# Latent attention: exponentials and low half taken per key tile instead of per pair of key tiles

## The chip, the cores and the metric

The program runs on one core of a Trainium2 chip. The metric is the device time of one execution in microseconds (us), as the median of repeated runs.

## The reference, cut to what matters

The model is two blocks. Each has an attention and a mixture of experts, on an input of 4 batches x 1024 tokens x 256 channels. The change touches only the attention of the first block's feed-forward part (latent attention: 16 heads of 64, keys and values from a latent of 32):

```python
ckv = x @ Wkva
kv_latent, k_rope = (ckv[:, :, :R], ckv[:, :, R:])
kv = (kv_latent @ Wkvb).reshape(b, t, H, NOPE).transpose(0, 2, 1, 3)
...
q = jnp.concatenate([q_nope, _rope(q_rope)], axis=-1)
k = jnp.concatenate([kv, _rope(k_rope)], axis=-1)
v = jnp.concatenate([kv, jnp.zeros_like(k_rope)], axis=-1)
att = jnp.einsum('bhqd,bhkd->bhqk', q, k) / jnp.sqrt(jnp.float32(D))
mask = jnp.tril(jnp.ones((t, t), dtype=bool))
att = jnp.where(mask, att, jnp.float32(-jnp.inf))
att = jax.nn.softmax(att, axis=-1)
y = jnp.einsum('bhqk,bhkd->bhqd', att, v)
```

## The kernel before

The program is five stages one after the other: windowed attention, latent attention, experts, rope attention, experts. The change is in `latent_attention` (tiles and semaphores named l_).

The work there is cut into **steps** m = 0 to 63, 16 for each batch. A step takes four heads and two query tiles of 128 tokens. Under the causal mask the two tiles have nine key tiles between them. Each of these is a **slot**, and one **unit** of work u = 9m + i, with i = 0 to 8. So there are 576 units. One unit is 128 keys by 4 heads x 128 queries: 512 columns, one bank of the accumulator memory. For each unit

- TensorE computes the scores (`score`, lines L1683 to L1687, into l_s),
- ScalarE takes the exponential rounded to the short format (`exp_high`, L1514, into l_Phi), then the full exponential in place (`exp_full`, L1518, l_s on l_s),
- VectorE subtracts the two (`low`, L1284, into l_Plo),
- TensorE multiplies both parts with the values (`weigh`, L1698, into l_o).

The score buffer is `S2`, two pairs of banks, so four units are in flight. `score(u)` waits until `low(u - 4)` is done (`pe.wait_ge(lowered, u - 3)`). `weigh` runs LAG = 4 slots behind `score`. In the kernel before, ScalarE works on a whole pair s of units (u = 2s and 2s + 1) in one instruction of 1024 columns, when the second of the pair is scored. VectorE takes the two halves of the pair one behind the other. `weigh`'s signal `weighed` frees the Phi and Plo buffers, three pairs each.

Each engine runs its own list in the order written out by the loop `for m, i in steps`. Besides the units, the lists hold for each step:

- the row maxima of a later step: `maximum` on TensorE (L1659, L1663, into l_mx, two banks) and `rowmax` on VectorE (L1271), 9 or 10 per step; `maximum` waits for the `rowmax` of two chunks before,
- `evacuate` on ScalarE (L1526, l_o to l_Osb), two per step, after the last `weigh` of a query tile; the next query tile's first `weigh` waits for it, and around it TensorE scores one unit further ahead (`L.opens`, `L.scores`),
- the next queries (`query` L1611, `query_high` L1500 and L1502, `query_low` L1255), which go through DRAM on SyncE's queue (`swap_query`, `store_query`, `load_query`) and come back as l_QA and l_QB,
- every fourth step two output projections (`out`, L1626, 48 matmuls), and in steps 4 to 15 of each batch but the last the normalisation and the keys of the next batch (VectorE L1215 to L1245, TensorE L1586 to L1598).

SyncE's list for a step is: reciprocals out, `swap_query`, the sums of `evacuate` out (L1170), their copy back, the row maxima (`place_max`, L1113), `store_query` (L1102), sums in, `load_query` (L1120, L1122).

Of the kernel before, what the change touches and what calls it, by code (L numbers as in the profile page):

```python
# [7 lines left out]
F32 = mybir.dt.float32  # L8
BF16 = mybir.dt.bfloat16
F32R = mybir.dt.float32r  # L10
ALU = mybir.AluOpType
ACT = mybir.ActivationFunctionType
# [6 lines left out]
HALF = 512  # L19
# [13 lines left out]
L_HEADS, L_D, LATENT, ROPE = 16, 64, 32, 32  # L33
# [820 lines left out]
class LatentPlan:  # L854
# [7 lines left out]
    UNITS, LAG = 9, 4  # L862
# [110 lines left out]
def latent_attention(nc, sems, X, Ud, ROWSd, ident, identb, causal, eps, W, K, nxt):  # L973
    L = LatentPlan()
    UNITS, LAG = L.UNITS, L.LAG
    with ExitStack() as ctx:
        def sb(name, shape, dt=F32):
            return ctx.enter_context(nc.sbuf_tensor("l_" + name, shape, dt))

        def signal(name):  # L980
            return sems.enter_context(nc.semaphore("l_" + name))
# [19 lines left out]
        Phi, Plo = sb("Phi", [P, 3, 2, 4, P], F32R), sb("Plo", [P, 3, 2, 4, P], F32R)  # L1001
# [16 lines left out]
        S2 = [ctx.enter_context(nc.psum_tensor(f"l_s{i}", [P, 2 * HALF], F32)) for i in range(2)]  # L1018
# [11 lines left out]
        scored, weighed, maxed, reduced = (signal(n) for n in ("scored", "weighed", "maxed", "reduced"))  # L1030
        exped, lowered, evacuated = signal("exped"), signal("lowered"), signal("evacuated")
# [177 lines left out]
        def _(v):  # L1209
            v.memset(V[:, :, :, 0:64].bitcast(F32), 1.0).then_inc(consts, 1)  # L1210
            v.memset(V[:, :, :, 128:192].bitcast(F32), 1.0).then_inc(consts, 1)
            def stats1(b, t):
                if t == 0:
                    v.wait_ge(xload, 16 * b)
                v.bn_stats(st[:, t, :], xb[:, t, :]).then_inc(stat1, 1)  # L1215

            def mean1(b):
                v.wait_ge(stat1, 2 * TT * (b - 1) + TT)
                for t in range(TT):
                    v.bn_aggr(mv[:, t, :], st[:, t, :]).then_inc(stat1, 1)  # L1220

            def normalize(b, t):
                if t == 0:
                    v.wait_ge(rstd_ready, 2 * b - 1)
                v.tensor_scalar(xb[:, t, :], xb[:, t, :], mv[:, t, 0:1], rstd[:, t:t + 1],
                                ALU.subtract, ALU.mult).then_inc(normed, 1)
# [26 lines left out]
            def query_low(n):  # L1253
                v.wait_ge(qact, 2 * n + 2)
                v.tensor_tensor(qs[:, n % 2, 1, 0, :], PJ[:, 0:2 * P], qs[:, n % 2, 0, 0, :].bitcast(F32),  # L1255
                                ALU.subtract).then_inc(freed_v, 1)

            def add_out(quad, t):
                m = 4 * quad
                b = m // 16  # L1260
                row = ub[:, b % 2, L.tile(m, t), :]
                v.wait_ge(filled, L.use["out", (quad, t)] + 1)
                v.tensor_tensor(row, row, bank_of("out", (quad, t))[:, 0:C], ALU.add).then_inc(freed_v, 1)

            def rowmax(number, n, chunk):
                t, h0, h1, k0, k1 = chunk
                at = 4 * t + 4 * (k0 > 0)
                v.wait_ge(maxed, number + 1)
                if number == L.before(n) and n >= 2:
                    v.wait_ge(filled, L.use["max", n - 2] + 1)  # L1270
                v.tensor_reduce(negmax[:, n % 2, at + h0:at + h1], piece_of(number, chunk), AX.X, ALU.max,  # L1271
                                negate=True).then_inc(reduced, 1)

            def join_max(n):
                v.wait_ge(reduced, L.before(n + 1))
                v.tensor_tensor(negmax[:, n % 2, 4:8], negmax[:, n % 2, 4:8], negmax[:, n % 2, 8:12], ALU.min)\
                    .then_inc(joined, 1)

            def low(s):
                v.wait_ge(exped, 2 * s + 2)  # L1280
                if s >= 3:
                    v.wait_ge(weighed, 2 * s - 4)
                for x in range(2):
                    v.tensor_tensor(Plo[:, s % 3, x].rearrange("p h q -> p (h q)"),  # L1284
                                    S2[s % 2][:, x * HALF:(x + 1) * HALF],
                                    Phi[:, s % 3, x].rearrange("p h q -> p (h q)").bitcast(F32), ALU.subtract)\
                        .then_inc(lowered, 1)

            def weights_low(half):
                part = slice(4 * half, 4 * half + 4)  # L1290
                v.wait_ge(weights, KC + half + 1)
                v.tensor_tensor(w2lo[:, part, :].rearrange("p n c -> p (n c)"), S2[half][:, :],
                                w2hi[:, part, :].rearrange("p n c -> p (n c)").bitcast(F32), ALU.subtract)\
                    .then_inc(wlow, 1)

            def invert(c):
                v.wait_ge(sready[c % 2], 16 * (c // 2 + 1))
                if c >= 2:
                    v.wait_ge(rstored[c % 2], 16 * (c // 2))
                v.reciprocal(rsum[:, c % 2, :], sums[:, c % 2, :]).then_inc(inverse, 1)  # L1300
# [6 lines left out]
            for m, i in steps:  # L1307
                u = m * UNITS + i
                if i == 0 and L.is_step(m - 2):
                    invert(m - 2)  # L1310
                if i == 2 and L.asks(m + 3):
                    query_low(m + 3)
                if i in (6, 8) and m % 4 == 2 and m >= 6:
                    add_out((m - 6) // 4, (i - 6) // 2)
                if i == 3 and L.is_step(m + 1):
                    join_max(m + 1)
                for job in L.jobs(m, i):
                    rowmax(*job)
                if m == -1 and i in (3, 4):
                    weights_low(i - 3)  # L1320
                if u % 2 == 0 and 0 < u <= L.STEPS * UNITS:
                    low(u // 2 - 1)
                if L.is_step(m) and m // 16 + 1 < B:
                    b, ls = m // 16 + 1, m % 16
                    if ls == 4 and i >= 1:
                        stats1(b, i - 1)
                    if (ls, i) == (5, 0):
                        mean1(b)
                    at = UNITS * (ls - 5) + i - 3
                    if 0 <= at < TT:  # L1330
                        normalize(b, at)
                    if ls == 7 and i >= 1:
                        stats2(b, i - 1)
                    if (ls, i) == (8, 0):
                        mean2(b)
                    at = UNITS * (ls - 8) + i - 3
                    if 0 <= at < TT:
                        rms(b, at)
                    if (ls, i) == (12, 8):
                        value_low(b)  # L1340
                if m == 52 and i >= 1:
                    nxt.stats_of(v, i - 1)
                if (m, i) == (53, 0):
                    nxt.aggregate(v)
                if m == 54 and i >= 1:
                    nxt.divide(v, i - 1)
# [123 lines left out]
        def _(a):  # L1470
# [36 lines left out]
                    a.wait_ge(mready[n % 2], 32 * (n // 2))  # L1507
                a.activation(mrow[:, n % 2, :], PJ[0:8, 0:P], ACT.Copy).then_inc(freed_a, 1)

            def exp_high(s):  # L1510
                a.wait_ge(scored, 2 * s + 2)
                if s >= 3:
                    a.wait_ge(weighed, 2 * s - 4)
                a.activation(Phi[:, s % 3].rearrange("p u h q -> p (u h q)"), S2[s % 2][:, :], ACT.Exp,  # L1514
                             scale=L_D ** -0.5).then_inc(exped, 1)

            def exp_full(s):
                a.activation(S2[s % 2][:, :], S2[s % 2][:, :], ACT.Exp, scale=L_D ** -0.5).then_inc(exped, 1)  # L1518

            def evacuate(group):  # L1520
                m, t = group // 2, group % 2
# [29 lines left out]
            for m, i in steps:  # L1551
                u = m * UNITS + i
                group = L.evacuated(u)
                if i == 0 and L.is_step(m - 3):
                    outputs_high(m - 3)
                if L.is_step(m) and u % 2 == 1:
                    exp_high(u // 2)
                if group is not None:
                    evacuate(group)
                if L.is_step(m) and u % 2 == 1:  # L1560
                    exp_full(u // 2)
                if i == 1 and L.asks(m + 3):
                    query_high(m + 3)
                if i == 4 and L.is_step(m + 1):
                    max_row(m + 1)
                at = L.piece(m, i)
                if at:
                    piece(*at)
                if L.is_step(m) and m // 16 + 1 < B:
                    b, ls = m // 16 + 1, m % 16  # L1570
                    if (ls, i) in ((12, 7), (13, 7)):
                        keys_high(b, ls - 12)
# [1540 lines left out]
```

## Time and profile before

| what | us |
|---|---|
| median of 3 runs (lowest, highest) | 2580.61 (2579.28, 2582.89) |
| the profiled execution's own time | 2586.34 |
| its span in the trace | 2584.6 |
| latent stage, first to last score | 434.7 to 1478.9 |

The profiled execution lasted 1.7 us more than its span. In the trace an engine's busy time is the union of its instructions. Matmuls are pipelined, so one that is shown with 0.28 us can be followed by the next after 0.12 us; a gap on TensorE is therefore read from the starts. Weight loads are an engine row of their own (PEld). DVE is VectorE, ACT ScalarE, POOL GpSimd, SPq SyncE's queue.

### The profile page before, as it was taken

The page shows a single profiled execution, that of the slowest core. Times are in us where ns is not written, and L with a number is a line of the kernel's source. Part 1 is how long each engine was busy: PE and PEld are TensorE (multiplying, and loading weights), DVE is VectorE, ACT ScalarE, POOL GpSimd, SP SyncE. Part 2 cuts the span into 40 slices and gives each one's busy share as a digit, 9 for nine tenths or more (in the row PEclk, how much of TensorE's full clock was granted, in tenths as well). Part 3 has the DMA queues.
Part 4 walks back from the last instruction along what each step waited for, and adds up shares of the span by engine and source line. Part 5 has one row for each costly group of instructions (what it writes and reads, how often), then busy time and mean ns, then how long its engine had stood idle before and what let it go on. Part 6 is the DMA issues. An engine that isn't in the chain of part 4 may idle for free. (4 is left out here: it accounts for less than half of the span.)

```text
span 2584.6 us, 45266 instructions
## 1 busy us (share of the span) xinstructions
PE 2365.7 (92%) x16756; PEld 1955.3 (76%) x16756; DVE 1812.6 (70%) x3346; ACT 1340.9 (52%) x2031; POOL 930.2 (36%) x1042
## 2 busy tenths in 40 slices
PE   7998867999999999999999879999778888999999
PEld 5777655777777777777777768888667777888887
DVE  6888874787778777877787656666566657666564
ACT  5666543666666676667666643332234443333322
POOL 0323334364546464645444321121346641010000
PEclk8999987999999999999999979999889998999999
DMA  4011104433343334333433152332301113121221
GB/s 143 19 44 53 30 18 138 122 106 102 109 144 108 108 112 144 107 103 106 139 108 109 57 196 60 93 103 74 125 9 35 36 47 120 38 77 46 73 58 42
DMA packets 193179, 223.60 MB, mean 87 GB/s; under 512 B 37160, under 2 KB 156608, under 8 KB 189312
## 3 DMA queue, kind: packets, MB, share of 16 engines
q1 hardware_dynamic: 192960, 220.71, 29.3%
q8 instruction: 134, 2.20, 0.4%
q14 instruction: 85, 0.70, 0.1%
HBM read 150.75 MB, written 55.47 MB: 80 GB/s over the span
## 5 line engine op out<-in xcount | busy, mean ns | idle before, releaser
L1271 DVE TENSOR_REDUCE l_negmax<-l_mx 128x1 f32<-128x512 f32 (+3 forms) x608 | 390.8, 652 | 74.9 <-PE l_mx L1663 74.2
L1284 DVE TENSOR_TENSOR l_Plo<-l_s,l_Phi 128x512 fp32r<-128x512 f32 x576 | 368.8, 682 | 24.0 <-ACT l_s L1518 21.7
L1514 ACT ACTIVATE l_Phi<-l_s 128x1024 fp32r<-128x1024 f32 x288 | 293.7, 1020 | 136.3 <-PE l_s L1687 135.0
L1698 PE MATMUL l_o<-l_Phi,l_V 128*128 128x256 f32 x1152 | 301.6, 284 | 1.2 <-DVE l_Plo L1284 0.8
L1698 PE MATMUL l_o<-l_Plo,l_V 128*128 128x256 f32 x1152 | 299.4, 282 | 0.0
L1663 PE MATMUL l_mx<-l_KK,l_QA 128*128 128x512 f32 (+3 forms) x768 | 278.6, 402 | 20.7 <-DMA l_QB<-l_qd 11.2
L1518 ACT ACTIVATE l_s<-l_s 128x1024 f32<-128x1024 f32 x288 | 294.2, 1021 | 0.0
L2834 ACT ACTIVATE m_hidhi<-m_h 128x512 fp32r<-128x512 f32 x168 | 106.4, 633 | 355.5 <-DVE m_h L2683 355.5
L1685 PE MATMUL l_s<-l_QA,l_KK 128*128 128x512 f32 x576 | 257.6, 447 | 22.0 <-DVE l_Plo L1284 18.5
L1698 PEld LDWEIGHTS l_o<-l_Plo,l_V 128*128 128x128 f32 x1152 | 218.2, 189 | 16.1
L1687 PE MATMUL l_s<-l_QB,l_KL 65*128 65x512 f32 (+1 forms) x576 | 230.1, 399 | 0.0
L1698 PEld LDWEIGHTS l_o<-l_Phi,l_V 128*128 128x128 f32 x1152 | 218.9, 190 | 14.3 <-issue 4.3
L1423 POOL TENSOR_TENSOR l_Osb<-l_Osb,l_R 64x512 f32<-64x512 f32 x128 | 164.4, 1284 | 131.3 <-DMA l_R<-l_rd 125.5
L2687 DVE TENSOR_TENSOR m_hidlo<-m_h,m_hidhi 128x512 fp32r<-128x512 f32 x168 | 122.6, 730 | 105.8 <-ACT m_hidhi L2834 105.8
L2936 PE MATMUL m_a<-m_wdhi,m_hidhi 128*128 128x256 f32 x672 | 194.0, 289 | 0.1
L2936 PE MATMUL m_a<-m_wdhi,m_hidlo 128*128 128x256 f32 x672 | 190.2, 283 | 0.0
L2936 PE MATMUL m_a<-m_wdlo,m_hidhi 128*128 128x256 f32 x672 | 190.0, 283 | 0.0
L1663 PEld LDWEIGHTS l_mx<-l_KK,l_QA 128*128 128x128 f32 x768 | 141.2, 198 | 43.7 <-DMA l_QB<-l_qd 21.5
L2840 ACT ACTIVATE m_sg<-m_g 128x512 f32<-128x512 f32 x168 | 99.5, 592 | 124.3 <-PE m_g L2923 124.1
L1685 PEld LDWEIGHTS l_s<-l_QA,l_KK 128*128 128x128 f32 x576 | 110.8, 192 | 58.7 <-DVE l_Plo L1284 49.9
L1407 POOL TENSOR_TENSOR l_rp<-l_rp,next_store 128x256 f32<-128x256 f32 x64 | 47.1, 737 | 298.6 <-DMA l_rps<-l_rp 298.0
L2675 DVE TENSOR_TENSOR m_sg<-m_sg,m_spread 128x512 f32<-128x512 f32 x124 | 89.3, 720 | 78.4 <-ACT m_sg L2840 71.7
(473 smaller groups left out, 6370.1 us busy)
## 6 DMA issues: line engine op xcount, KB each, us to landing
l_qd<-l_qs SPq DMA_DIRECT2D x256, 128.0 KB, 2.3
l_QA<-l_qd SPq DMA_DIRECT2D x64, 512.0 KB, 3.6
l_QB<-l_qd SPq DMA_DIRECT2D x64, 256.0 KB, 4.4
l_R<-l_rd SPq DMA_DIRECT2D x128, 128.0 KB, 2.9
m_spread<-m_combs SPq DMA_DIRECT2D x62, 256.0 KB, 5.2
m_spread<-m_combs SPq DMA_DIRECT2D x124, 128.0 KB, 4.9
xs<-next_store SPq DMA_DIRECT2D x32, 256.0 KB, 2.0
l_rps<-l_rp SPq DMA_DIRECT2D x128, 64.0 KB, 1.9
```

The lines of the kernel that those rows point to most:

```text
L1271: v.tensor_reduce(negmax[:, n % 2, at + h0:at + h1], piece_of(number, chunk), AX.X, ALU.max, negate=True).then_inc(reduced, 1)
L1284: v.tensor_tensor(Plo[:, s % 3, x].rearrange("p h q -> p (h q)"), S2[s % 2][:, x * HALF:(x + 1) * HALF], Phi[:, s % 3, x].rearrange("p h q ...
L1423: g.tensor_tensor(Osb[rows, r % 3, :, 0:2 * P], Osb[rows, r % 3, :, odd * 2 * P:(odd + 1) * 2 * P], R[rows, r % 2], ALU.mult).then_inc(nor ...
L1514: a.activation(Phi[:, s % 3].rearrange("p u h q -> p (u h q)"), S2[s % 2][:, :], ACT.Exp, scale=L_D ** -0.5).then_inc(exped, 1)
L1518: a.activation(S2[s % 2][:, :], S2[s % 2][:, :], ACT.Exp, scale=L_D ** -0.5).then_inc(exped, 1)
L1663: mm = pe.matmul(bank[:, h - h0, :], QA[:, n % 4, h, t, :], KK[:, b % 2, k0 * P:k1 * P], start=not diagonal, stop=(h == h1 - 1), skip_grou ...
L1685: pe.matmul(bank, KK[:, b % 2, k * P:(k + 1) * P], QA[:, m % 4, :, t, :], start=not diagonal, stop=False, skip_group_check=diagonal)
L1687: pe.matmul(bank, KL[rows, b % 2, k * P:(k + 1) * P], QB[rows, m % 4, :, t, :], start=False, stop=True, skip_group_check=diagonal).then_in ...
L1698: mm = pe.matmul(O[:, odd * 2 * P:(odd + 1) * 2 * P].rearrange("p (j q) -> p j q", j=2), V[:, b % 2, k, 64 - 64 * odd:192 - 64 * odd], src ...
L2687: v.tensor_tensor(hidlo[:, n % 3, :], h[:, n % 2, :], hidhi[:, n % 3, :].bitcast(F32), ALU.subtract).then_inc(low, 1)
L2834: a.activation(hidhi[:, n % 3, :], h[:, n % 2, :], ACT.Copy).then_inc(high, 1)
L2936: mm = pe.matmul(acc[q // 2][:, (q % 2) * C:(q % 2 + 1) * C], x[:, n % 3, q * P:(q + 1) * P], w[:, j, :], start=(j == 0 and q % 2 == 0 and ...
```

## The change

Both exponentials and the subtraction are issued for each unit of 512 columns. ScalarE waits for one more score and not for two. VectorE's subtraction waits for the second exponential of its own unit. The reuse of a Phi or Plo slot is counted in units as well (`weighed` at u - 5, from the seventh unit on). Buffers, TensorE's list, SyncE's and GpSimd's list are as before.

```diff
-            def low(s):
-                v.wait_ge(exped, 2 * s + 2)
-                if s >= 3:
-                    v.wait_ge(weighed, 2 * s - 4)
-                for x in range(2):
-                    v.tensor_tensor(Plo[:, s % 3, x].rearrange("p h q -> p (h q)"),
-                                    S2[s % 2][:, x * HALF:(x + 1) * HALF],
-                                    Phi[:, s % 3, x].rearrange("p h q -> p (h q)").bitcast(F32), ALU.subtract)\
-                        .then_inc(lowered, 1)
+            def low(u):
+                s, x = u // 2, u % 2
+                v.wait_ge(exped, 2 * u + 2)
+                if u >= 6:
+                    v.wait_ge(weighed, u - 5)
+                v.tensor_tensor(Plo[:, s % 3, x].rearrange("p h q -> p (h q)"), S2[s % 2][:, x * HALF:(x + 1) * HALF],
+                                Phi[:, s % 3, x].rearrange("p h q -> p (h q)").bitcast(F32), ALU.subtract)\
+                    .then_inc(lowered, 1)
...
-                if u % 2 == 0 and 0 < u <= L.STEPS * UNITS:
-                    low(u // 2 - 1)
+                if 0 < u <= L.STEPS * UNITS:
+                    low(u - 1)
...
-            def exp_high(s):
-                a.wait_ge(scored, 2 * s + 2)
-                if s >= 3:
-                    a.wait_ge(weighed, 2 * s - 4)
-                a.activation(Phi[:, s % 3].rearrange("p u h q -> p (u h q)"), S2[s % 2][:, :], ACT.Exp,
+            def scores_of(u):
+                return S2[u // 2 % 2][:, u % 2 * HALF:(u % 2 + 1) * HALF]
+
+            def exp_high(u):
+                a.wait_ge(scored, u + 1)
+                if u >= 6:
+                    a.wait_ge(weighed, u - 5)
+                a.activation(Phi[:, u // 2 % 3, u % 2].rearrange("p h q -> p (h q)"), scores_of(u), ACT.Exp,
                              scale=L_D ** -0.5).then_inc(exped, 1)
 
-            def exp_full(s):
-                a.activation(S2[s % 2][:, :], S2[s % 2][:, :], ACT.Exp, scale=L_D ** -0.5).then_inc(exped, 1)
+            def exp_full(u):
+                a.activation(scores_of(u), scores_of(u), ACT.Exp, scale=L_D ** -0.5).then_inc(exped, 1)
...
-                if L.is_step(m) and u % 2 == 1:
-                    exp_high(u // 2)
+                if L.is_step(m):
+                    exp_high(u)
                 if group is not None:
                     evacuate(group)
-                if L.is_step(m) and u % 2 == 1:
-                    exp_full(u // 2)
+                if L.is_step(m):
+                    exp_full(u)
```

ScalarE's list in step 2, from the query copies of slot 1 on, in the kernel before. L1514 and L1518 are the two exponentials, L1526 the evacuations of l_o, L1508 the row of maxima:

```order
L1500 ACTIVATE l_rp<-l_pj 128x256
L1502 ACTIVATE l_qs<-l_pj 128x256
L1514 ACTIVATE l_Phi<-l_s 128x1024
L1526 ACTIVATE l_Osb<-l_o 128x512
L1518 ACTIVATE l_s<-l_s 128x1024
L1526 ACTIVATE l_Osb<-l_o 128x512
L1508 ACTIVATE l_mrow<-l_pj 8x128
L1514 ACTIVATE l_Phi<-l_s 128x1024
L1518 ACTIVATE l_s<-l_s 128x1024
```

The same place in the changed kernel, where the exponentials are L1516 and L1520, the evacuation L1528 and the row of maxima L1507:

```order
L1499 ACTIVATE l_rp<-l_pj 128x256
L1501 ACTIVATE l_qs<-l_pj 128x256
L1516 ACTIVATE l_Phi<-l_s 128x512
L1520 ACTIVATE l_s<-l_s 128x512
L1516 ACTIVATE l_Phi<-l_s 128x512
L1528 ACTIVATE l_Osb<-l_o 128x512
L1520 ACTIVATE l_s<-l_s 128x512
L1516 ACTIVATE l_Phi<-l_s 128x512
L1528 ACTIVATE l_Osb<-l_o 128x512
L1520 ACTIVATE l_s<-l_s 128x512
L1507 ACTIVATE l_mrow<-l_pj 8x128
```

Every slot now has its two exponentials. The second evacuation stood ahead of the next pair and now has the first exponential of its own slot ahead of it.

VectorE's list in step 1, from slot 2 on, before. L1255 is the low half of a query, L1271 a row maximum, L1276 joins maxima, L1284 is the subtraction:

```order
L1255 TENSOR_TENSOR l_qs<-l_pj,l_qs 128x256
L1271 TENSOR_REDUCE l_negmax<-l_mx 128x4
L1276 TENSOR_TENSOR l_negmax<-l_negmax 128x4
L1271 TENSOR_REDUCE l_negmax<-l_mx 128x1
L1284 TENSOR_TENSOR l_Plo<-l_s,l_Phi 128x512 x2
L1271 TENSOR_REDUCE l_negmax<-l_mx 128x1 x2
L1284 TENSOR_TENSOR l_Plo<-l_s,l_Phi 128x512 x2
```

And in the changed kernel:

```order
L1255 TENSOR_TENSOR l_qs<-l_pj,l_qs 128x256
L1271 TENSOR_REDUCE l_negmax<-l_mx 128x4
L1284 TENSOR_TENSOR l_Plo<-l_s,l_Phi 128x512
L1276 TENSOR_TENSOR l_negmax<-l_negmax 128x4
L1271 TENSOR_REDUCE l_negmax<-l_mx 128x1
L1284 TENSOR_TENSOR l_Plo<-l_s,l_Phi 128x512
L1271 TENSOR_REDUCE l_negmax<-l_mx 128x1
L1284 TENSOR_TENSOR l_Plo<-l_s,l_Phi 128x512
```

The subtractions stood in twos behind every second row maximum. They now stand singly, one in each slot: the first half of a pair moved up by one slot, the second half stayed.

## Rows read from the trace of the kernel before

**Rows 1.** The page: TensorE's and other engines' busy time over the span.
```profile
PE 2365.7 (92%) x16756; PEld 1955.3 (76%) x16756; DVE 1812.6 (70%) x3346; ACT 1340.9 (52%) x2031; POOL 930.2 (36%) x1042
```

**Rows 2.** Windows: stage, steps 21, 24, 29; busy PE, PEld, DVE, ACT, POOL; clock.
```profile
434.70:1478.90 1044.20, 999.53 (x6043) 803.65 (x6042) 810.09 (x1565) 716.98 (x977) 518.67 (x578) 1.00 0.39 112
780.64:795.37 14.73, 14.16 (x85) 11.07 (x83) 14.26 (x38) 10.80 (x15) 9.54 (x12) 1.00 0.41 119
...
830.31:845.58 15.27, 14.08 (x85) 11.19 (x83) 14.48 (x38) 11.15 (x16) 8.89 (x11) 1.00 0.47 128
...
914.52:928.67 14.15, 13.95 (x83) 11.09 (x82) 12.46 (x24) 10.25 (x15) 10.06 (x11) 1.00 0.44 125
```

**Rows 3.** Waits of matmuls and weight loads in the latent stage: total us, times, longest.
```profile
PE l_s L1685 <- DVE l_Plo L1284: 18.5, 57, 1.0
PE l_mx L1663 <- DMA l_QB<-l_qd: 11.2, 13, 2.2
PE l_s L1683 <- DVE l_Plo L1284: 5.1, 10, 0.9
PE l_mx L1659 <- DVE l_negmax L1271: 3.8, 4, 1.6
PE l_s L1685 <- ACT l_Osb L1526: 1.9, 6, 0.3
...
PEld l_s L1685 <- DVE l_Plo L1284: 49.9, 83, 1.2
PEld l_mx L1659 <- DVE l_negmax L1271: 31.3, 99, 2.0
PEld l_mx L1663 <- DMA l_QB<-l_qd: 21.5, 26, 2.6
PEld l_s L1683 <- DVE l_Plo L1284: 8.5, 15, 1.1
```

**Rows 4.** Timeline in step 25: ScalarE, VectorE, TensorE around a wait (start, us).
```profile
843.32 1.03 ACT L1518 ACTIVATE l_s<-l_s 128x1024 f32<-128x1024 f32 x1
...
845.67 0.83 DVE L1245 TENSOR_SCALAR next_rows<-next_store,next_rstd 128x256 f32<-128x256 f32 x1
846.42 0.68 DVE L1271 TENSOR_REDUCE l_negmax<-l_mx 128x2 f32<-128x512 f32 x1
847.02 1.27 DVE L1284 TENSOR_TENSOR l_Plo<-l_s,l_Phi 128x512 fp32r<-128x512 f32 x2
...
846.47 0.28 PE L1698 MATMUL l_o<-l_Plo,l_V 128*128 128x256 f32 x1
847.75 0.50 PE L1685 MATMUL l_s<-l_QA,l_KK 128*128 128x512 f32 x1 [0.99 <-DVE l_Plo L1284]
```

**Rows 5.** Timeline of TensorE: one slot without a wait, score to score.
```profile
914.17 0.28 PE L1698 MATMUL l_o<-l_Plo,l_V 128*128 128x256 f32 x1
914.29 0.40 PE L1685 MATMUL l_s<-l_QA,l_KK 128*128 128x512 f32 x1
...
915.59 0.40 PE L1685 MATMUL l_s<-l_QA,l_KK 128*128 128x512 f32 x1
```

**Rows 6.** Groups by line and form in the latent stage: ScalarE and VectorE.
```profile
L1514 ACT ACTIVATE l_Phi<-l_s 128x1024 fp32r<-128x1024 f32 x288 | 293.7, 1020 | 136.3 <-PE l_s L1687 135.0
...
L1284 DVE TENSOR_TENSOR l_Plo<-l_s,l_Phi 128x512 fp32r<-128x512 f32 x576 | 368.8, 682 | 24.0 <-ACT l_s L1518 21.7 <-PE l_o L1698 0.9
```

**Rows 7.** Timeline of ScalarE: instructions back to back, 1024 and 512 columns wide.
```profile
899.96 1.02 ACT L1514 ACTIVATE l_Phi<-l_s 128x1024 fp32r<-128x1024 f32 x1
900.86 1.03 ACT L1518 ACTIVATE l_s<-l_s 128x1024 f32<-128x1024 f32 x1
...
912.36 0.60 ACT L1526 ACTIVATE l_Osb<-l_o 128x512 f32<-128x512 f32 x1
912.85 1.02 ACT L1518 ACTIVATE l_s<-l_s 128x1024 f32<-128x1024 f32 x1
```

**Rows 8.** Waits of SyncE's queue in the latent stage: total us, times, longest.
```profile
SPq L1170 <- ACT l_Osb L1526: 135.2, 63, 5.0
```

## The prediction

> **What bounds the kernel now.** I read the page first. TensorE is shown busy for 92% of the span, VectorE for 70%, ScalarE for 52% [rows 1]. The reader is to see that TensorE carries the program. The windows of the latent stage say the same: it lasts 1044.2 us, with TensorE at 999.5, VectorE at 810 and ScalarE at 717, at the full granted clock of 1.00 [rows 2]. But TensorE's busy time covers up holes, since a matmul shown with 0.28 us lets the next one start after 0.12 [rows 5]. A slot in which it waits for nothing takes 1.30 us from score to score [rows 5].
>
> So I read the waits of matmuls and of weight loads next [rows 3]. In this stage TensorE waits for four things: a score for VectorE's subtraction (L1685 and L1683 on l_Plo), a maximum for a row maximum two chunks back (L1659 on l_negmax), the first maximum of a step for the queries from DRAM (l_QB), and almost never ScalarE's evacuation (1.9 us). The first is the largest and is the one that this change touches.
>
> **How late the subtraction is, and why.** The buffer holds four units. Score u waits for the subtraction of u - 4. Without waits it has four slots less the time of one score, some 5.2 - 0.5 = 4.7 us. Where TensorE scores one unit ahead it has a slot less, 3.4 us. The first unit of a pair now waits one slot for the second (1.3), then for 0.90 until the second exponential starts [rows 7], its 1.02 [rows 6, 7] and 0.68 for the subtraction [rows 6]: 3.9 us. The second unit takes 0.90 + 1.02 + 0.60 + 0.68 = 3.2. To both is added what VectorE has queued ahead. The first is thus over 3.4, and every place where TensorE runs ahead with the wrong parity waits. One such wait is in [rows 4]. The second exponential of the pair is over at 843.32 + 1.03 = 844.35. The two subtractions start at 847.02 only, behind the normalisation of the next batch and a row maximum. The first is done at about 847.7, and the score starts at 847.75.
>
> **The change part by part.**
>
> *The subtraction's waits go.* Per unit the way is one 512-column exponential, the start of the next (0.49), that one's end (0.60) and 0.68, in all 1.8 us instead of 3.9 and 3.2. The 0.49 and the 0.60 are those of a 512-column copy of the same engine, L1526 [rows 7]; I take them for the exponential too, since at 1024 columns half of 1.02 would be below and 1.02 is a sure ceiling. Even 1.8 plus two queued VectorE instructions (1.3) is 3.1, under 3.4. So I let this wait go altogether. Its size has two ends: matmuls show 18.5 + 5.1 = 23.6 us, weight loads 49.9 + 8.5 = 58.4 us in 98 waits [rows 3]. The first is short, because it counts from the shown end of a pipelined matmul. In [rows 4] the next matmul was due at 846.47 + 0.12 = 846.59 and came at 847.75, which is 1.16 lost where the row says 0.99. With 0.17 more for each of 98 waits it is 23.6 + 16.7 = **40 us**.
>
> *VectorE's list becomes even.* Its work is the same 576 subtractions of 0.68 us [rows 6]. The first half of each pair moves up one slot, so a row maximum never stands behind two subtractions. The waits of l_mx for l_negmax are 3.8 us by matmuls and 31.3 by weight loads [rows 3]; the ends are no gain and 35. Near the matmuls' figure, since the row maxima are as many as before, I take **3 us**.
>
> *ScalarE's instructions double.* By the timeline an instruction of 1024 columns lets the next start after 0.90 us, one of 512 after 0.49 [rows 7]. A pair then costs 4 x 0.49 - 2 x 0.90 = 0.16 us more, 288 pairs 46 us. ScalarE is at 717 of 1044 us [rows 2] and goes to some 763 of 1017, 75%. What hides it is that idle time, of which 135 us stand right ahead of the exponentials, waiting for scores [rows 6]. I cost it at nothing; uncovered it would cost up to 46. The Trainium skill (ScalarE: Activation LUTs, What ACT_TABLE_LOAD costs) gives 186 ns + 0.833 ns a column with 93 ns of overlap, which makes 0.52 and 0.95 us and 54 us for the stage. Its Perfetto Trace Analysis (Optimizing Scalar/DVE Operations) holds that grouping pays where the engine is saturated, and breaking up where it is not but causes bubbles elsewhere; by the first this change would be a loss, by the second a gain.
>
> *Part is given back to the queries.* In 26 of 64 steps the first maximum already waits for l_QB, 21.5 us by weight loads, 11.2 by matmuls [rows 3]. That load stands in SyncE's queue behind the stores of the evacuated sums, for which the queue waits 135 us, in nearly every step [rows 8]. Behind them it takes fixed DMA times that a faster TensorE does not shorten. The gain is 40 / 64 = 0.63 us a step; in 26 steps that is 16 us. The evacuation itself comes earlier when slots are faster, and it stands behind a shorter exponential, so I take half, and 2 us for steps that begin to wait: **10 us back**. Bounds: nothing, and 0.63 x 64 = 40.
>
> *Part is kept by VectorE.* Where the next batch is prepared, VectorE is busy 14.26 of 14.73 us and 14.48 of 15.27 (steps 21 and 24); in step 29 without that work it is 12.46 of 14.15 [rows 2]. Some 12 steps (four in each of three batches) are like the first two and cannot give more than the 0.47 and 0.79 left. I take 0.5 us each off the gain: **6 us back**.
>
> **Sum.** -40 - 3 + 10 + 6 = -27 us, all in the latent stage, which goes from 1044 to about 1017 us. The profiled execution took 2586.3 us, with a span of 2584.6, so a profile like it would show about 2559. The median of the runs shown is 2580.6, 5.7 below that execution; from it the change gives 2553.6, or **2554 us**.
>
> **Rivals.**
>
> 1. *The score waits go and the rest with them.* The queries are in time and the row maxima as well: -40, and up to -10 more by the l_negmax rows and the 1.9 us of the evacuation, 2531 to 2541. For it: the evacuation comes behind an exponential half as long. Against it: 26 steps wait for queries already. Chance 0.10.
> 2. *Most is given back.* The queries take 0.63 us in two steps of three (27 us) and VectorE another 6, so that 5 to 14 us are left: 2567 to 2575. For it: SyncE's chain of DMAs has a fixed length and is the next thing late. Chance 0.12.
> 3. *No change that can be measured,* that is within 0.2% or 5 us: 2576 to 2586. The waits for l_Plo would turn out to be VectorE's whole load and not the order in it, as [rows 4] would allow: the exponentials were done 2.7 us before. Against it: step 29 waits for nothing of that and VectorE has 1.7 us free. Chance 0.08.
> 4. *Slower.* The second evacuation of even slots now has an exponential ahead of it that first waits for its own score. ScalarE takes its list in order, so behind that wait stand the evacuation, the query copies and the row of maxima, and for them wait TensorE's next query tile and SyncE's queue. If the half of the 128 evacuations that had none ahead come 0.49 us later each and nothing covers it, that is 64 x 0.49 = 31 us, less what the score waits give. It decides from the point where an evacuation comes later than the two scores and the maximum that TensorE does ahead, about 0.9 us; now it waits 1.9 us in all [rows 3]. It would need the 31 and ScalarE's uncovered 46 us to pass the 43 won: with all of the 46 it is 34 us slower, 2615, with half of it 11, 2592. Chance 0.07.
>
> **How the numbers follow.** The forecast's own case, a gain of 14 to 40 us, has 0.63; the likeliest value is 2554. The range of 8 in 10 reaches from 2538 (score waits gone, 3 us for the row maxima, nothing back) to 2575 (most given back); outside lie rivals 3 and 4 and half of rival 1. Faster by over 0.2%, about what a measurement of this kernel can tell: 0.63 + 0.10 + 0.12 = 0.85. The same: 0.08. Slower: 0.07.
>
> **What the changed kernel's profile would show.** Right: the waits of L1685 and L1683 for l_Plo nearly gone (under 10 us by weight loads); 1152 exponentials of 512 columns of about 0.6 us; ScalarE's busy time in the stage between 740 and 780; the wait for l_QB grown to 30 to 40 us by weight loads; steps 21 and 24 not under 14.3 us. Wrong, if waits for l_Plo stay with ScalarE's second exponential as their cause, if l_o or l_s waits for l_Osb reach 10 us, or if the wait for l_negmax grows: then the subtractions in odd slots hold up the row maxima. A lower granted clock in the stage would make every term wrong; now it is 1.00 throughout.

## The result, and the profile after

| | median us | runs | ratio to before (95% interval) |
|---|---|---|---|
| before | 2585.2 (2576.98 to 2594.26) | 20 | |
| changed | 2575.64 (2564.71 to 2585.57) | 20 | 0.9968 (0.9957 to 0.9979) |

The change makes the kernel 0.32% faster, some 8 us, where 27 were forecast. (The two medians are 9.6 us apart; the ratio is used from here on.) The direction was right, the size was not. The time lies just outside the range (2575.64 against 2575). That it is outside at all has to do with the base: the prediction counted from 2580.6 us, the median of three runs, and the 20 runs here have 2585.2. A gain of 8 us from 2580.6 would have been 2572, inside the range and far from its likeliest value. The single profiled execution has a span of 2571.1 us, 13.5 below that of before. It is among the quicker ones of a kernel whose runs lie 21 us apart, so the sizes below are taken from the ratios, and the trace is read for places. In the trace the latent stage is 15.7 us shorter (1044.2 to 1028.5).

The waits of TensorE's matmuls and weight loads in the latent stage of the changed kernel, as in [rows 3] (total us, times, longest; L1687 is the score, L1661 and L1665 the maximum, L1700 the product):

```profile
PE l_mx L1665 <- DMA l_QB<-l_qd: 30.0, 30, 2.1
PE l_mx L1661 <- DVE l_negmax L1271: 3.9, 7, 1.0
PE l_o L1700 <- ACT l_Osb L1528: 1.7, 3, 0.8
PE l_mx L1665 <- DVE l_negmax L1271: 1.0, 2, 0.6
...
PEld l_mx L1661 <- DVE l_negmax L1271: 52.2, 165, 1.4
PEld l_mx L1665 <- DMA l_QB<-l_qd: 47.8, 39, 2.5
...
PEld l_o L1700 <- DVE l_Plo L1284: 7.1, 15, 1.2
PEld l_s L1687 <- DVE l_Plo L1284: 5.9, 12, 0.8
```

The scores' wait for VectorE's subtraction is nearly gone: 58.4 us of weight loads became 5.9, and no matmul row of it is left. In its place stands the wait for the queries from DRAM. It went from 11.2 to 30.0 us by matmuls, and from 26 to 39 of 64 steps by weight loads.

ScalarE and VectorE in the same stage, by line and form, as in [rows 6]:

```profile
L1520 ACT ACTIVATE l_s<-l_s 128x512 f32<-128x512 f32 x576 | 341.3, 592 | 0.0
L1516 ACT ACTIVATE l_Phi<-l_s 128x512 fp32r<-128x512 f32 x576 | 339.1, 589 | 106.1 <-PE l_s L1689 104.3
...
L1284 DVE TENSOR_TENSOR l_Plo<-l_s,l_Phi 128x512 fp32r<-128x512 f32 x576 | 391.4, 680 | 12.6 <-ACT l_s L1520 11.6
```

The windows of the changed kernel: steps 21, 24 and 29, step 30, and the stage (busy us of PE, PEld, DVE, ACT, POOL, then the granted clock), as in [rows 2]:

```profile
769.92:784.46 14.54, 13.71 (x85) 11.17 (x83) 13.97 (x37) 11.14 (x25) 9.12 (x11) 1.00 0.43 120
818.15:832.89 14.74, 14.12 (x84) 11.13 (x83) 14.67 (x40) 11.50 (x25) 9.22 (x11) 1.00 0.43 119
...
900.95:914.63 13.68, 13.68 (x84) 11.20 (x82) 11.91 (x23) 11.35 (x24) 9.68 (x11) 1.00 0.44 120
914.63:935.61 20.98, 19.41 (x129) 16.58 (x127) 12.66 (x24) 13.11 (x27) 12.21 (x12) 1.00 0.51 140
434.50:1463.00 1028.50, 989.74 (x6039) 805.63 (x6038) 798.63 (x1564) 754.92 (x1552) 518.33 (x577) 0.99 0.40 114
```

Step 29 went from 14.15 to 13.68 us and TensorE is shown with no gap in it. Step 21 went from 14.73 to 14.54 and step 24 from 15.27 to 14.74. VectorE is busy for 13.97 and 14.67 us of them. The stage's granted clock is shown as 0.99 and was 1.00. In stretches of 100 us it is 0.98 from 434, 0.98 from 1134 and 0.97 from 1334; before, it was 0.95 from 434 and 1.00 in the others. By these figures some 2 us more of full clock were lost, which explains little of the 19 us that are missing.

Now one wait for the queries in full, one of the longer ones. In step 29 ScalarE evacuates, and SyncE's queue takes up what stands behind it. The timelines of ScalarE, SyncE and TensorE in the changed kernel (start, duration):

```profile
907.83 0.60 ACT L1528 ACTIVATE l_Osb<-l_o 128x512 f32<-128x512 f32 x1
908.32 0.59 ACT L1520 ACTIVATE l_s<-l_s 128x512 f32<-128x512 f32 x1
908.84 0.59 ACT L1516 ACTIVATE l_Phi<-l_s 128x512 fp32r<-128x512 f32 x1
...
905.67 1.15 SPq L1094 DMA_DIRECT2D l_rps<-l_rp  x2
908.45 0.66 SPq L1170 DMA_DIRECT2D l_sd<-l_Osb  x1
909.15 0.60 SPq L1171 DMA_DIRECT2D l_sd<-l_Osb  x1
909.85 1.13 SPq L1177 DMA_DIRECT2D l_R<-l_rd  x2
911.07 1.35 SPq L1113 DMA_DIRECT2D l_QB<-l_mrow  x2
912.54 1.82 SPq L1102 DMA_DIRECT2D l_qd<-l_qs  x4
914.46 0.40 SPq L1187 DMA_DIRECT2D l_sums<-l_sd  x1
916.29 0.34 SPq L1120 DMA_DIRECT2D l_QA<-l_qd  x1
916.68 1.36 SPq L1122 DMA_DIRECT2D l_QB<-l_qd  x1
918.09 0.59 SPq L1086 DMA_DIRECT2D l_KK<-l_KK  x1
...
920.36 0.40 PE L1689 MATMUL l_s<-l_QB,l_KL 128*128 128x512 f32 x1
922.33 0.47 PE L1665 MATMUL l_mx<-l_KK,l_QA 128*128 128x512 f32 x1 [1.57 <-DMA l_QB<-l_qd]
```

The evacuation ends at 908.43 and the queue, idle since 906.8, goes on at once. Twelve DMAs and one wait for landed stores later it issues the load of l_QB, at 916.68. In the trace that load landed at 921.87, 13.4 us after the end of the evacuation. TensorE goes on at 922.33, after 13.9 us; without its wait of 1.57 the maximum would have come after 12.3. So the queries are late by 1.1 us. The rest of this wait is not theirs, though the profile puts all of it down to l_QB. The step whose maximum this is begins a batch, so it also waits for that batch's keys (l_KK, issued at 918.09), and these landed at 922.24. That happens in three steps only.

In the other steps the chain is about as long. From the end of the second evacuation to the landing of l_QB it takes a median of 13.1 us in the changed kernel and 13.1 in the kernel before (steps 4 to 63; means 13.3 and 13.3). A faster TensorE does not shorten it. What became shorter is the time until TensorE asks for the queries. For three steps of every four the medians of that time, less the wait, were 13.3, 13.4 and 14.0 us before and are 12.4, 12.6 and 12.9 now. For the fourth, whose time holds the two output projections, it is about 18 in both, and there the chain is hardly ever late. Note the two copies into l_R, 1.13 us: they stand behind the evacuation's wait though they need nothing of it.

### The profile page after: what moved, and what is told of

The parts are those of the page before. It is cut to its first block and busy times, and to the rows that moved or that the text cites. A ratio compares the mean times of both kernels' runs of the same rounds, so it can differ in the third digit from the quotient of the medians.

```text
span 2571.1 us, 46412 instructions
## 1 busy us (share of the span) xinstructions
PE 2352.5 (91%) x16756; PEld 1955.7 (76%) x16756; DVE 1802.2 (70%) x3346; ACT 1378.4 (54%) x2607; POOL 931.2 (36%) x1042
## 5 line engine op out<-in xcount | busy, mean ns | idle before, releaser
L1271 DVE TENSOR_REDUCE l_negmax<-l_mx 128x1 f32<-128x512 f32 (+3 forms) x608 | 393.2, 652 | 69.0 <-PE l_mx L1665 66.0
L1284 DVE TENSOR_TENSOR l_Plo<-l_s,l_Phi 128x512 fp32r<-128x512 f32 x576 | 391.4, 680 | 12.6 <-ACT l_s L1520 11.6
L1516 ACT ACTIVATE l_Phi<-l_s 128x512 fp32r<-128x512 f32 x576 | 339.1, 589 | 106.1 <-PE l_s L1689 104.3
L1520 ACT ACTIVATE l_s<-l_s 128x512 f32<-128x512 f32 x576 | 341.3, 592 | 0.0
L1665 PE MATMUL l_mx<-l_KK,l_QA 128*128 128x512 f32 (+3 forms) x768 | 281.5, 406 | 42.8 <-DMA l_QB<-l_qd 30.0
L1700 PE MATMUL l_o<-l_Phi,l_V 128*128 128x256 f32 x1152 | 302.1, 284 | 1.7 <-ACT l_Osb L1528 1.7
L1700 PE MATMUL l_o<-l_Plo,l_V 128*128 128x256 f32 x1152 | 299.7, 282 | 0.0
L1687 PE MATMUL l_s<-l_QA,l_KK 128*128 128x512 f32 x576 | 250.8, 435 | 0.7 <-DMA l_QB<-l_mrow 0.4
L1700 PEld LDWEIGHTS l_o<-l_Phi,l_V 128*128 128x128 f32 x1152 | 219.5, 191 | 17.1 <-DVE l_Plo L1284 7.1
L1700 PEld LDWEIGHTS l_o<-l_Plo,l_V 128*128 128x128 f32 x1152 | 218.4, 190 | 15.7
L1665 PEld LDWEIGHTS l_mx<-l_KK,l_QA 128*128 128x128 f32 x768 | 141.8, 198 | 71.2 <-DMA l_QB<-l_qd 47.8
L2685 DVE TENSOR_TENSOR m_h<-m_u,m_sg 128x512 f32<-128x512 f32 x168 | 116.0, 691 | 39.6 <-PE m_u L2925 17.4
```

Of the source, the lines that this page charges most:

```text
L1516: a.activation(Phi[:, u // 2 % 3, u % 2].rearrange("p h q -> p (h q)"), scores_of(u), ACT.Exp, scale=L_D ** -0.5).then_inc(exped, 1)
L1520: a.activation(scores_of(u), scores_of(u), ACT.Exp, scale=L_D ** -0.5).then_inc(exped, 1)
L1665: mm = pe.matmul(bank[:, h - h0, :], QA[:, n % 4, h, t, :], KK[:, b % 2, k0 * P:k1 * P], start=not diagonal, stop=(h == h1 - 1), skip_grou ...
L1687: pe.matmul(bank, KK[:, b % 2, k * P:(k + 1) * P], QA[:, m % 4, :, t, :], start=not diagonal, stop=False, skip_group_check=diagonal)
L1700: mm = pe.matmul(O[:, odd * 2 * P:(odd + 1) * 2 * P].rearrange("p (j q) -> p j q", j=2), V[:, b % 2, k, 64 - 64 * odd:192 - 64 * odd], src ...
L2685: v.tensor_tensor(h[:, n % 2, :], Ub[n % 2][:, :], sg[:, n % 2, :], ALU.mult).then_inc(mul, 1)
```

## The experiments

Two theories stood against each other. **Queries:** the finer exponentials do what was forecast, but the DMA chain from the evacuation to the queries has a fixed length and takes most of it back. **Load:** the doubled work of ScalarE's list and VectorE's full list took it back, and the waits only show up elsewhere. All times are against runs of the kernel before on the same chip. The changed kernel was not run again beside them, so it is compared through its ratio of 0.9968. Three of the ten kernels are edits of the kernel before, so that each cut of the chain is measured with and without the finer exponentials, and two have only a part of the change. A difference of two ratios is good to some 0.2%, or 5 us.

**1. The maximum waits for l_QA alone.** It never reads l_QB.

```diff
-                    .then_inc(qready[d % 4], 16)
+                    .then_inc(qbready[d % 4], 16)
...
-                    pe.wait_ge(qready[n % 4], 32 * (n // 4 + 1))
+                    pe.wait_ge(qready[n % 4], 16 * (n // 4 + 1))
...
                 if u % UNITS == 0:
+                    pe.wait_ge(qbready[m % 4], 16 * (m // 4 + 1))
                     pe.wait_ge(mready[m % 2], 32 * (m // 2 + 1))
```

> Changed kernel, but the first maximum of a step waits for l_QA alone; l_QB's 64 rows get a semaphore of their own, for which the step's first score waits. Queries theory (the gain of the finer exponentials was given back because the DMA chain from the evacuation to the queries has a fixed length): l_QA lands some 1.2 us ahead of l_QB, so most of the 30.0 us of matmul waits for the queries goes (under 10 left), and the time is 15 to 25 us under the changed kernel's, ratio to before 0.987 to 0.991. Load theory (ScalarE's and VectorE's own work took the gain back): the wait goes, others take its place, and the ratio stays at 0.995 to 0.998.

Measured: 2545.9 us, ratio 0.9869 (0.9848 to 0.9889), 26 us under the changed kernel by the ratios. The matmul waits for the queries are 4.2 us. This is as the queries theory has it. Under the load theory the time would have stayed, with other waits in place of the one removed. Some other waits did grow (the output projection's for GpSimd from 0.8 to 10.0 us by matmuls, those for l_negmax from 4.9 to 9.9), but the time fell all the same.

**2. The copies into l_R ahead of the stores of the sums.**

```diff
+                if L.is_step(r):
+                    sp.wait_ge(rstored[r % 2], 16 * (r // 2 + 1))
+                    if r >= 2:
+                        sp.wait_ge(normal, 2 * (r - 1))
+                    for odd in range(2):
+                        sp.dma_start(R[64 * odd:64 * odd + 64, r % 2].rearrange("p t q -> p (t q)"),
+                                     RD[r % 2, odd].partition_broadcast(64)).then_inc(rready[r % 2], 16)
                 if L.is_step(c):
                     sp.wait_ge(evacuated, 2 * c + 2)
...
-                if L.is_step(r):
-                    sp.wait_ge(rstored[r % 2], 16 * (r // 2 + 1))
```

> Changed kernel, but in SyncE's list the two copies of the reciprocals into l_R stand ahead of the stores of the evacuated sums, where the queue idles anyway, and not behind them. Nothing else differs. Queries theory: the chain from the evacuation to the queries is 1.13 us shorter in each step, the matmuls' wait for the queries falls from 30.0 to about 8 us, and the ratio to before is 0.986 to 0.991. Load theory: 0.995 to 0.998, with l_negmax or l_Osb waits grown by what the queries' lost.

Measured: 2551.47 us, ratio 0.9882 (0.9866 to 0.9899). The queries' wait is 12.5 us by matmuls, where 8 were expected. From the evacuation to the landing of l_QB it is now a median of 12.1 us and not 13.1. The queue's waits moved with it. With the copies first, they are (total us, times, longest; L1158 stores the reciprocals, L1171 is the copy into l_R, L1177 now the store of the sums):

```profile
SPq L1158 <- DVE l_rsum L1299: 90.9, 38, 7.3
SPq L1171 <- DMA l_rd<-l_rsum: 37.1, 26, 4.5
SPq L1113 <- ACT l_mrow L1507: 29.6, 56, 6.1
SPq L1177 <- ACT l_Osb L1528: 29.1, 52, 2.5
```

In the changed kernel the queue waited 148.4 us for the evacuation; here it waits 29.1. It waits earlier in its list instead, for the reciprocals: 90.9 us (55.9 before this edit) and 37.1. Behind the evacuation it now also waits for the row of maxima (L1113), 29.6 us in 56 steps.

**3. The same reordering on the kernel before.**

> The kernel before with the same reordering of SyncE's list. Queries theory: before, the queries cost at most the 11.2 us of matmul waits, so 5 to 11 us are won, ratio 0.996 to 0.998, and the finer exponentials are then worth 15 to 25 us on top where they were worth 8. Load theory: the difference between with and without finer exponentials stays at 8 us.

Measured: 2576.97 us, ratio 0.998 (0.9969 to 0.9991). The cut that is worth 22 us with finer exponentials (0.9968 to 0.9882) is worth 5 without them.

**4. Only the exponentials by unit, the subtractions in twos.**

```diff
-                v.wait_ge(exped, 2 * u + 2)
+                v.wait_ge(exped, 4 * s + 4)
...
-                if 0 < u <= L.STEPS * UNITS:
-                    low(u - 1)
+                if u % 2 == 0 and 0 < u <= L.STEPS * UNITS:
+                    low(u - 2)
+                    low(u - 1)
```

> Changed kernel, but VectorE's two subtractions of a pair stand together again behind the pair's last exponential; only the exponentials are by unit. Queries theory: waits of scores for l_Plo are between the two kernels (58.4 and 5.9 us by weight loads), some 30, since the row maxima stand behind two subtractions again; ratio 0.997 to 1.000. Load theory: ScalarE's added work without VectorE's evenness makes it slower than before, 1.002 or more.

Measured: 2577.54 us, ratio 0.9986 (0.9975 to 0.9997). The ratio is in the queries theory's range, and the load theory's slower kernel did not come. But the waits were expected to be halved and are not. The weight loads' waits of this kernel (L1688 and L1686 are the score):

```profile
PEld l_s L1688 <- DVE l_Plo L1284: 47.0, 69, 1.8
...
PEld l_mx L1662 <- DVE l_negmax L1271: 30.5, 98, 1.9
PEld l_mx L1666 <- DMA l_QB<-l_qd: 21.9, 23, 3.8
PEld l_s L1686 <- DVE l_Plo L1284: 7.0, 15, 0.9
```

54.0 us of score waits, against 58.4 before. Exponentials by unit alone remove almost none; VectorE's list has to change with them. Here even the first half of a pair is subtracted only after the pair's last exponential, so this kernel can't tell whether what counts is that the first half is subtracted earlier or that it stands by itself.

**5. Both cuts together, on the changed kernel.**

> Changed kernel with both cuts of the queries' chain: l_QA's own semaphore and the copies into l_R ahead of the stores of the sums. Queries theory: alone they left 4.2 and 12.5 us of matmul waits for the queries, together none; the ratio to before is 0.983 to 0.987, and what is left are waits for l_negmax. If something else bound once the queries are in time, it stays at the better of the two, 0.987.

Measured: 2541.83 us, ratio 0.9838 (0.9823 to 0.9854), the fastest kernel here, 1.6% under the kernel before. Its waits in the latent stage (L1663 and L1667 are the maximum, which now waits for l_QA):

```profile
PE l_pj L1630 <- POOL l_Ylo L1430: 9.0, 2, 5.1
PE l_mx L1663 <- DVE l_negmax L1273: 6.9, 10, 1.2
...
PE l_mx L1667 <- DMA l_QA<-l_qd: 3.7, 4, 2.0
PE l_mx L1667 <- DVE l_negmax L1273: 2.6, 5, 0.8
...
PEld l_mx L1663 <- DVE l_negmax L1273: 58.2, 168, 1.5
```

The ratio is as expected. The queries are down to 3.7 us, not to nothing. What is late next is VectorE's row maxima (6.9 and 2.6 us), as expected, and twice the output projection for GpSimd (9.0), which was not. Steps 21 and 24 and the stage, in windows:

```profile
436.00:1439.00 1003.00, 984.43 (x6042) 804.51 (x6040) 799.12 (x1564) 756.75 (x1553) 519.52 (x579) 1.00 0.40 117
763.35:777.71 14.36, 13.89 (x84) 11.11 (x83) 14.36 (x37) 12.03 (x26) 9.53 (x11) 1.00 0.37 101
811.81:826.69 14.88, 14.59 (x84) 11.05 (x83) 14.81 (x39) 11.97 (x26) 9.19 (x10) 1.00 0.47 137
```

In step 21 VectorE is busy 14.36 of 14.36 us, in step 24 14.81 of 14.88, so little more can be won in them.

**6. l_QA's own semaphore on the kernel before,** the edit of experiment 1.

> The kernel before with l_QA's own semaphore. Queries theory: the 11.2 us of matmul waits for the queries go in part, ratio 0.995 to 0.998, against 0.9869 with the same cut on the changed kernel; the finer exponentials are then worth 20 to 28 us. Load theory: the cut would win the same on both, some 26 us (0.990).

Measured: 2574.4 us, ratio 0.9967 (0.9955 to 0.9979): worth 9 us there and 26 with finer exponentials.

**7. The evacuation ahead of the first exponential of its slot.**

```diff
-                if L.is_step(m):
-                    exp_high(u)
                 if group is not None:
                     evacuate(group)
+                if L.is_step(m):
+                    exp_high(u)
```

> Changed kernel, but ScalarE's evacuation stands ahead of the first exponential of its slot, not behind it. The evacuation starts the queries' chain. If the 0.48 us of the exponential ahead of it delays it, the queue's wait for the evacuation (148.4 us in 64 steps) and the matmuls' wait for the queries (30.0) fall, and the time is 3 to 12 us under the changed kernel's, ratio 0.992 to 0.996. If the exponential is over before the last product, as the order of TensorE's list suggests (score, maximum, product), nothing changes or the later exponential costs 1 to 5 us: 0.997 to 0.999.

Measured: 2586.1 us, ratio 1.0014 (1.000 to 1.0028), 12 us over the changed kernel. Neither expectation holds: it is worse, not the same. Its ScalarE waits in the stage, whose profiled execution (2575.6 us) was the fastest of its 12 runs:

```profile
ACT l_Osb L1528 <- PE l_o L1700: 131.7, 87, 4.5
ACT l_Phi L1516 <- PE l_s L1689: 61.4, 32, 3.4
```

The evacuation waits for its product 131.7 us instead of 46.4, and now the exponential stands behind that wait. The evacuations got no earlier: the queue still waits 149.1 us for them, against 148.4. The chain from the evacuation to the landing of l_QB has a median of 13.0 us here, and the queries' wait is 31.0 us by matmuls against 30.0. So the order of the change, exponential first, does not delay the evacuation. Since the trace is that of an unusually short run, where the other 10 us go was not seen.

**8. Both cuts and 96 more exponentials.**

```diff
+                if u % 6 == 0:
+                    a.activation(Plo[:, u // 2 % 3, u % 2].rearrange("p h q -> p (h q)"), scores_of(u), ACT.Exp,
+                                 scale=L_D ** -0.5)
                 a.activation(Phi[:, u // 2 % 3, u % 2].rearrange("p h q -> p (h q)"), scores_of(u), ACT.Exp,
```

> Changed kernel with both cuts, and one more 512-column exponential ahead of the first one in every sixth unit, written to the Plo slot of that unit, which is overwritten afterwards: 96 x 0.48 = 46 us more work on ScalarE, as much as the split was estimated to add. If the split's work on ScalarE costs nothing on the way, the time is that of the kernel with both cuts within 5 us. If ScalarE's load is a part of what was given back, it is 10 us slower or more.

Measured: 2543.55 us, ratio 0.9842 (0.9827 to 0.9858), against 2541.83 and 0.9838 without them. By instruction starts 46 us were added; ScalarE's busy time in the stage rose by 38 us (756.75 to 795.04). That moves nothing that can be measured, even in the fastest kernel.

**9. Both cuts on the kernel before.**

> The kernel before with both cuts of the queries' chain. Alone they won 0.20% and 0.33% on it. Queries theory: they can't win more than the 11.2 us of matmul waits for the queries, so the ratio is 0.994 to 0.997; against 0.9838 with the finer exponentials these are then worth 26 to 33 us, what the prediction took for the score waits before anything is given back (40 + 3, less VectorE's 6). If the cuts act by something other than the queries, the ratio comes near 0.987.

Measured: 2570.39 us, ratio 0.9954 (0.9942 to 0.9967). Against 0.9838 the finer exponentials are worth 30 us here, within the 26 to 33 expected. The waits of this kernel's scores by matmuls, which they remove (L1688 and L1686 are the score):

```profile
PE l_s L1688 <- DVE l_Plo L1286: 24.3, 70, 1.4
PE l_s L1686 <- DVE l_Plo L1286: 5.5, 8, 1.2
```

**10. Both cuts, exponentials by unit, subtractions in twos.**

> Both cuts with exponentials by unit, but VectorE's two subtractions together again behind the pair. If VectorE's evenness is what removes the score waits, the ratio is that of the kernel before with both cuts within 4 us, 0.993 to 0.997. If the earlier exponentials bring it by themselves, it is near 0.984 to 0.987.

Measured: 2566.28 us, ratio 0.993 (0.9917 to 0.9944), 6 us under experiment 9 by the ratios, 4 by the medians. The rest of the way to 0.9838, 24 us, comes when VectorE subtracts each half as soon as its own exponentials are done. As in experiment 4, being earlier and standing singly are not told apart.

## Why the prediction was right or wrong

The runs make a table of what each part is worth. Ratio to before, and us of 2582:

| | exponentials by pair | by unit | the finer ones are worth |
|---|---|---|---|
| SyncE's list as it was | 1 | 0.9968 | 8 us |
| l_R first | 0.998 | 0.9882 | 25 us |
| l_QA's own semaphore | 0.9967 | 0.9869 | 25 us |
| both | 0.9954 | 0.9838 | 30 us |

- **The step that failed is "part is given back to the queries".** It took 10 us, half of 26 steps x 0.63 us, and 2 for others. The last row of the table says what the queries cost: 12 us before (1 to 0.9954) and 34 us with the finer exponentials (0.9968 to 0.9838). So 22 us were given back, good to some 6 us; the matmuls' waits for the queries grew by 18.8 (11.2 to 30.0). The mechanism was the one named, with its place; its size was a bit more than double. The reason for halving was that the evacuation itself would come earlier. It does, but so does its deadline. From slot 3 of one step, where the evacuation is, to slot 3 of the next, where the first maximum needs the queries, it is nine slots, a whole step. The chain of 13.1 us stayed, and the time for it fell from 13.3 to 14.0 us to 12.4 to 12.9 in three steps of four. So it is late in 39 of 64 steps by weight loads and not in 26, and steps that were in time by less than the gain became late. The prediction took the chain's length as fixed but never added it up. The average step would not have helped, since 15.9 us were forecast and the chain has 13.1: the steps without output projections had to be looked at by themselves.
- **"The subtraction's waits go", 40 us:** right in kind, 58.4 us of weight-load waits became 5.9. In size, with the chain out of the way, all that the finer exponentials do is worth 30 us, where 40 + 3 - 6 = 37 were forecast without the give-back. That is 7 us less, which a difference of two ratios, good to 5 us, hardly tells. The matmuls' own rows in experiment 9 show 29.8 us; the 16.7 us added to them in the prediction were not seen to come back.
- **Why they go** is borne out for the first half of each pair. In the trace of the kernel before, all 67 matmul waits of a score for l_Plo are for the subtraction of a first half, as the prediction had it. From the start of a unit's score to the end of its subtraction it took a median of 6.3 us for first halves and takes 4.4, which is 1.9 less where 2.1 were forecast (3.9 to 1.8). For second halves it is 5.2 and 4.9, 0.3 less where 1.4 were forecast. But exponentials by unit do not bring this by themselves. In experiment 4 a first half still takes 6.3, and that kernel is worth 4 us (0.9986), the one of experiment 10 6. The other 24 us need VectorE's list changed as well. [rows 4] hints at it: there the exponentials had been ready for 2.7 us, and the two subtractions stood behind other work (two pieces of the normalisation and two row maxima; the prediction named one). The change moves a first half up by one slot and also ends its standing together with the second. Which of the two counts is open: the kernel before with its two subtractions in two successive slots was not tried.
- **"VectorE's list becomes even", 3 us off l_negmax:** wrong sign. The weight loads' waits for it rose from 31.3 to 52.2 us, the matmuls' from 3.8 to 4.9. The prediction had named this as a sign of being wrong: the subtractions in odd slots would hold up the row maxima. The runs support that reading. In all six kernels with subtractions in twos, the faster ones too, these waits are 27 to 31 us, in all six with single ones 44 to 58. In the trace of the whole stage they stayed at about 32 us behind odd units' scores and rose from 8 to 29 behind even ones, where the row maximum now stands behind a subtraction.
- **"ScalarE's instructions double", nothing:** right. Its busy time in the stage went from 717 to 755 us (763 was the forecast), one exponential lasts 0.59 us, and the next instruction starts 0.48 us after the start of a first exponential and 0.52 after that of a second (medians of the trace; 908.32 to 908.84 is one of the latter). Experiment 8 adds 38 us of busy time to it for nothing. From the figures of the Trainium skill (ScalarE: Activation LUTs, What ACT_TABLE_LOAD costs) the estimate is 0.52 from start to start, which the later of the two agrees with. Of the two rules of the Trainium skill's Perfetto Trace Analysis (Optimizing Scalar/DVE Operations), the one on breaking up work of an engine that is not saturated held here: ScalarE is busy 755 of 1028.5 us, and the kernel is 8 us faster.
- **"Part is kept by VectorE", 6 us:** confirmed in place, but smaller. In the fastest kernel step 21 stays at 14.36 and step 24 at 14.88, and VectorE fills them. They gave 0.37 and 0.39 us, where 0.63 - 0.5 = 0.13 were forecast; step 29, which TensorE bounds, gave 0.47. So some 0.25 us a step were kept and not 0.5, an estimate of 3 us for 12 steps from these two.
- **The rivals.** The second, most is given back, is what happened: 5 to 14 us were its figure, 8 were measured. It had 0.12, too little for a chain that was already late in 26 of 64 steps. The fourth, that ScalarE's order delays the evacuation, is excluded by experiment 7, in which the other order gets it no earlier. The third, no change that can be measured, is excluded by the interval (0.9957 to 0.9979).
- **The signs.** As forecast came the waits for l_Plo (5.9 us), the length of an exponential, ScalarE's busy time and steps 21 and 24 over 14.3 us. The wait for l_QB by weight loads was to be 30 to 40 us and is 47.8.

## What to carry to other kernels

When a stall on the bound engine is removed, add up the fixed-length chains beside it (DMAs in a queue, their landings) from one trigger to its deadline, and compare each sum with the time that you forecast between the two, kind of step by kind of step, and not with the average. A chain that is late in some steps now was the bound in most here (26 of 64, then 39). Then look in the queue for what stands behind a wait that it does not need, and at each wait for what its reader does not read: two such edits, worth 12 us before the change, were worth 34 after it.

Breaking up an instruction pays by what it lets the next engine do in its list. Here ScalarE's finer exponentials alone were worth 4 to 6 us, and 30 together with VectorE's subtractions by unit. What moves in a list can also hold up what stands behind it, as with the row maxima.

## What the runs showed of the hardware that was not expected

The queries' second load, l_QB with 256 KB, took a median of 4.4 us from issue to landing in the kernel before, and l_QA with 512 KB, issued just ahead of it, 3.6. The smaller load takes longer to land in both kernels. Why was not tried:

```profile
l_QA<-l_qd SPq DMA_DIRECT2D x64, 512.0 KB, 3.6
l_QB<-l_qd SPq DMA_DIRECT2D x64, 256.0 KB, 4.4
```

The changed kernel's 20 runs lie 21 us apart, the 20 of the kernel before 17, and the four with both cuts 6 us (2536.39 to 2542.71). Twenty runs spread wider than four in any case, so that the chain's DMA times cause the spread is not shown.
